# Macaron transformer block on one core: smaller first token pieces, turned weights by copies, a routing sum on another engine

### Which function is being tuned?

```python
x = x + 0.5 * ffn0(layernorm(x))      # local attention in windows of 128, plus routed attention
x = x + latent_attention(layernorm(x))   # 16 heads of 8, causal, rotary
x = x + 0.5 * ffn0(layernorm(x))
x = x + 0.5 * experts(layernorm(x))
x = x + dense_attention(layernorm(x))    # 16 heads of 8, among the 16 sequences at one position
x = x + 0.5 * experts(layernorm(x))
```

### Which lines change?

Line numbers in the fences of the order are those of each version's own file.

**f1l.** Only the three straight results are multiplied (24 products in place of 40). ScalarE copies 128 x 384 to `weff` and signals; VectorE then makes results 3 and 4 out of 0 and 1 by eight column operations of 128 x 16, and GpSimd clears their other columns at the start of the stage.

```diff
-                    for n in range(5):
+                    for n in range(3):
                         for p in range(AH // 2):
...
-                    nc.scalar.copy(weff[:, 0:4], ps_s[:, 0])
-                    nc.scalar.copy(weff[:, 4], ps_s[:, 1, 0])
+                    nc.scalar.copy(weff[:, 0:3], ps_s[:, 0, 0:3]).then_inc(weff_sb, 1)
...
+                if at(i, NT + 2) and weff is not None:
+                    dve.wait_ge(weff_sb, 1)
+                    dve.wait_ge(turned_clear, 1)
+                    for t in range(2):
+                        straight, turned = (weff[:, k].rearrange("p (h d) -> p h d", h=AH) for k in (t, 3 + t))
+                        for d in range(4, AD, 2):
+                            nc.vector.tensor_scalar(turned[:, :, d:d + 1], straight[:, :, d + 1:d + 2], -1.0, None, ALU.mult)
+                            nc.vector.tensor_copy(turned[:, :, d + 1:d + 2], straight[:, :, d:d + 1])
```

```diff
-                    for part in range(3):
-                        route_dots(B - 1, part)
+                    route_dots(B - 1, 0)
...
+                if i == B and q == 3 and n == UQ - 1:
+                    dve.wait_ge(S["dot_step"], 8 * (B - 1) + 1)
+                    nc.vector.tensor_reduce(dots[:, :, TPB * (B - 1):TPB * B], prod[:], X_AX, ALU.add)
```

```diff
+        BOUNDS = (0, 8, 24, 44, 64)
+        STATS_IN = {-3: 1, -2: 2, -1: 3}
+        MATH_IN = {-3: 1, -1: 2, 0: 3}
...
-                for n in range(PARTS):
-                    act.dma_start(y[:, part(n)], source.rearrange(RUNS, p=P)[:, part(n)]).then_inc(x_in[n], 16)
+                load_part(act, 0)
...
                 sp.dma_start(ones8[:], w["ones8"]).then_inc(S["w_in"], 16)
+                load_part(sp, 1)
...
                 load_weights(sp)
+                for n in range(2, PARTS):
+                    load_part(sp, n)
...
-                if part_behind(i) in range(1, PARTS):
-                    deviation(part_behind(i))
...
+                if k == 12 and part_of(MATH_IN, i):
+                    deviation(part_of(MATH_IN, i))
...
+            def part_stats(n, k):
+                size = BOUNDS[n + 1] - BOUNDS[n]
+                over = 4 if n == 1 else 16
+                if k == 0:
+                    dve.wait_ge(x_in[n], 16)
+                    nc.vector.nop(nofuse=True)
+                if k < over:
+                    part_tiles(n, range(BOUNDS[n] + size * k // over, BOUNDS[n] + size * (k + 1) // over))
...
             def place(i, u, q, n):
                 k = 4 * q + n
+                if part_of(STATS_IN, i):
+                    part_stats(part_of(STATS_IN, i), k)
+                m = part_of(MATH_IN, i)
+                if m == 1 and k == 5:
+                    part_math(m, range(4))
+                if m and m > 1 and k in (2, 5, 7, 10):
+                    part_math(m, ((2, 5, 7, 10).index(k),))
+                if m and k == 14:
+                    part_math(m, (4,))
...
-                if part_behind(i) in range(1, PARTS):
-                    part_stats(part_behind(i))
```

More of the change, by code:

```diff
@@ L467, in _ @@
             nc.gpsimd.memset(ones[:], 1.0).then_inc(filled, 1)
+            if weff is not None:
+                nc.gpsimd.memset(weff[:, 3:5], 0.0).then_inc(turned_clear, 1)
             def body(i, u, d, r):
@@ L550, in body @@
                     pe.wait_ge(sub_ready, NT)
-                    for n in range(5):
+                    for n in range(3):
                         for p in range(AH // 2):
-                            last = nc.tensor.matmul(ps_s[:, n // 4, n % 4, 2 * AD * p:2 * AD * p + 2 * AD], wdT[:, n % 3, p, :],
+                            last = nc.tensor.matmul(ps_s[:, 0, n, 2 * AD * p:2 * AD * p + 2 * AD], wdT[:, n, p, :],
                                                     up2[:, n].rearrange("p s d -> p (s d)"), start=True, stop=True)
@@ L696, in body @@
                         rows = slice(64 * s, 64 * s + 64)
[L697 to L702, removed]
-                    last.then_inc(up_ready, 1)
+                        last = nc.vector.tensor_copy(up2[rows, :, s], wup[rows])
+                    last.then_inc(up_ready, 1)
+                if at(i, NT + 2) and weff is not None:
[6 more added lines that the diff above has]
+                            nc.vector.tensor_copy(turned[:, :, d + 1:d + 2], straight[:, :, d:d + 1])
                 if at(i, E0):
@@ L1250, in batches, with load_part, part_of @@
                 body(i, i % 2)
-        PARTS = 4
-        NPART = NT // PARTS
+        BOUNDS = (0, 8, 24, 44, 64)
+        PARTS = len(BOUNDS) - 1
+        STATS_IN = {-3: 1, -2: 2, -1: 3}
+        MATH_IN = {-3: 1, -1: 2, 0: 3}
         x_in = [A.sem(f"x_in{n}") for n in range(PARTS)]
         def part(n):
-            return slice(NPART * n, NPART * n + NPART)
-        def part_behind(i):
-            return i + 4 if isinstance(i, int) and i < 0 and not latent else None
+            return slice(BOUNDS[n], BOUNDS[n + 1])
+        def load_part(eng, n):
+            eng.dma_start(y[:, part(n)], source.rearrange(RUNS, p=P)[:, part(n)]).then_inc(x_in[n], 16)
+        def part_of(table, i):
+            return table.get(i) if isinstance(i, int) and not latent else None
         PV_AT = {2: 0, 4: 1, 6: 3, 8: 2}
@@ L1843, in make_xn @@
             def make_xn(b, tiles=range(TPB)):
-                if not latent and isinstance(b, int) and b * TPB % NPART == 0 and tiles[0] == 0:
-                    act.wait_ge(S["shift_ready"], b * TPB // NPART + 1)
+                if not latent and isinstance(b, int) and b * TPB in BOUNDS and tiles[0] == 0:
+                    act.wait_ge(S["shift_ready"], BOUNDS.index(b * TPB) + 1)
                 if past(b, 1):
@@ L1870, in _, with part_tiles, part_math @@
             ch = Chain(dve, S["n_step"])
-            def part_stats(n):
+            def part_tiles(n, tiles):
+                for j in tiles:
+                    last = nc.vector.bn_stats(stats[:, j], y[:, j])
+                if tiles[-1] == BOUNDS[n + 1] - 1:
+                    ch.step(last)
+            def part_math(n, steps):
                 p = part(n)
[L1874 to L1877, removed]
@@ L1891, in _ @@
             else:
-                part_stats(0)
+                dve.wait_ge(x_in[0], 16)
+                nc.vector.nop(nofuse=True)
+                part_tiles(0, range(BOUNDS[1]))
+                part_math(0, range(5))
                 dve.wait_ge(S["w_in"], W_IN)
```

27 lines of the change are left out of this document (17 added, 10 removed).

### Where does the old version spend its time?

The page is one execution under the profiler, slowest core; times in us unless marked ns, Lnnn a source line. Parts: engine busy times, 40 slices in busy tenths (PEclk is TensorE's granted clock), DMA queues, the critical chain, the costliest instruction groups (busy, mean ns, idle before and its releaser), DMA issues. The chain is left out here.

```text
span 3156.8 us, 72883 instructions
## 1 busy us (share of the span) xinstructions
PE 2729.0 (86%) x24406; PEld 1826.4 (58%) x24406; DVE 2288.7 (73%) x6052; ACT 1825.7 (58%) x3760; POOL 1591.3 (50%) x1872
## 2 busy tenths in 40 slices
PE   7999998999599999999788999899895369998874
PEld 4777887777233333333477888677773135555652
DVE  5998775888489988887488777699782267775741
ACT  3777664555156666666477666455551148786521
POOL 1222323876447766664322232577555356662555
PEclk9999998999689999999899999899995569998875
DMA  4000000000233333331000000000063346553532
GB/s 112 1 0 1 1 0 1 1 0 1 74 82 82 82 82 77 76 75 41 14 0 0 1 1 0 1 1 0 18 158 69 81 124 151 143 140 92 145 91 30
DMA packets 155616, 161.59 MB, mean 51 GB/s; under 512 B 42001, under 2 KB 133905, under 8 KB 154641
## 3 DMA queue, kind: packets, MB, share of 16 engines
q1 hardware_dynamic: 145616, 146.90, 18.7%
q0 software_dynamic: 9216, 7.87, 1.9%
q10 hardware_dynamic: 576, 4.19, 0.3%
HBM read 83.24 MB, written 74.60 MB: 50 GB/s over the span
## 5 line engine op out<-in xcount | busy, mean ns | idle before, releaser
L1938 DVE CUSTOM_DVE_ANT_0 la_ps<-la_ps,la_tri 128x512 f32<-128x512 f32 (+3 forms) x1024 | 481.5, 514 | 93.6 <-PE la_ps L1484 86.6
L1762 ACT ACTIVATE la_prob<-la_ps 128x512 f32<-128x512 f32 x640 | 373.8, 602 | 240.2 <-PE la_ps L1495 233.2
L475 POOL TENSOR_TENSOR f2l_prob<-f2l_prob,f2l_rec 128x512 f32<-128x512 f32 x128 | 133.0, 1060 | 330.6 <-DVE f2l_rec L673 330.6
L475 POOL TENSOR_TENSOR f1l_prob<-f1l_prob,f1l_rec 128x512 f32<-128x512 f32 x128 | 133.0, 1060 | 328.5 <-DVE f1l_rec L673 328.5
L1484 PE MATMUL la_ps<-la_ks,la_qs 48*128 48x512 bf16 (+3 forms) x1024 | 255.0, 317 | 47.2 <-DVE la_mx L1938 29.2
L1350 POOL TENSOR_SCALAR_AFFINE_SELECT la_prob<-la_prob 128x512 f32<-128x512 f32 x256 | 159.3, 634 | 208.9 <-ACT la_prob L1762 208.6
L1495 PE MATMUL la_ps<-la_qs,la_ks 50*128 50x512 bf16 (+3 forms) x1024 | 241.4, 308 | 5.2 <-ACT la_prob L1762 2.2
L1936 DVE TENSOR_REDUCE ca_mx<-ca_ps 128x4 f32<-128x512 f32 x256 | 173.7, 687 | 90.9 <-PE ca_ps L1484 89.6
L1495 PEld LDWEIGHTS la_ps<-la_qs,la_ks 50*128 50x128 bf16 x1024 | 66.9, 94 | 234.7 <-ACT la_prob L1762 163.1
L1762 ACT ACTIVATE ca_prob<-ca_ps 128x512 f32<-128x512 f32 x256 | 152.1, 602 | 85.0 <-PE ca_ps L1495 85.0
L1527 PE MATMUL la_ps_o<-la_prob,la_v 128*32 128x512 f32 (+3 forms) x2048 | 196.0, 456 | 0.0
(11 more groups left out here) (539 smaller groups left out, 7977.8 us busy)
## 6 DMA issues: line engine op xcount, KB each, us to landing
stack_image<-la_parts SPq DMA_DIRECT2D x192, 128.0 KB, 2.4
stack_image<-ca_parts SPq DMA_DIRECT2D x192, 128.0 KB, 2.4
la_qs<-stack_image SPq DMA_DIRECT2D x64, 192.0 KB, 3.6
la_ks<-stack_image SPq DMA_DIRECT2D x64, 192.0 KB, 4.4
ca_qs<-stack_image SPq DMA_DIRECT2D x64, 192.0 KB, 3.5
ca_ks<-stack_image SPq DMA_DIRECT2D x64, 192.0 KB, 4.5
gather_table<-fw_wqkv SPq DMA_DIRECT2D x16, 256.0 KB, 2.4
gather_table<-m_pr SPq DMA_DIRECT2D x32, 128.0 KB, 2.3
```

The lines of the kernel that those rows point to most:

```text
L475: nc.gpsimd.tensor_tensor(pr[:, g], pr[:, g], rc[:, g].rearrange("p (h o) -> p h o", o=1).broadcast_to([P, PAIRS, P]), ALU.mult).then_inc( ...
L1762: nc.scalar.activation(prob[q % 2][:, n], ps2[n % 2][:], ACT.Exp, scale=SM).then_inc(S["p_sb"], 1)
L1938: last = nc.vector.tensor_tensor_reduce(bank[:, col:col + width], bank[:, col:col + width], tri[:, T - width:T], 1.0, -BIG, ALU.add, ALU.m ...
```

### How fast was the old version?

| what | value |
|---|---|
| median of 3 runs | 3169.9 us (3168.26 to 3171.17) |
| the profiled execution, its own time | 3158.49 us |
| its span, first to last instruction | 3156.8 us |
| mean granted TensorE clock | 0.91 of 2.4 GHz |
| PE busy | 2729.0 us, 86% |
| DVE busy | 2288.7 us, 73% |
| ACT busy | 1825.7 us, 58% |
| POOL busy | 1591.3 us, 50% |

### Did it help?

Run time went down by 0.57%.

The changed kernel takes 3148.0 us (median of 20 runs, 3140.03 to 3160.26), the kernel before 3167.7 us (20 runs, 3151.83 to 3173.11). The ratio of all runs is 0.9943, with a 95% interval of 0.9932 to 0.9954: 18.1 us less (14.6 to 21.5); the two medians alone differ by 19.7. Forecast were 25.5 us less, 3144.4 us, in a range of 3137 to 3157. The direction and the range held; the forecast gain is 7.4 us larger than the measured one. The profiled execution took 3140.03 us, the one before 3158.49.

What follows compares the result with a forecast made beforehand. No one engine bounds the whole; the change touches idle time at stage borders. Terms 7.8 + 3.1 + 7.8 + 4.6 + 5.7 - 3.5 = 25.5 us, so 3169.9 - 25.5 = 3144.4 us, range 3137 to 3157.

Steps and rivals of the forecast that it cites:

- Turned weights: End of the first local attention: 24 products instead of 40, plus eight column operations, save net 7.8 us (3.7 to 9.6).
- Routing sum: End of the latent attention: one VectorE sum replaces seven GpSimd additions, saving 3.1 us (2.5 to 3.3).
- Start: Start of the dense attention: smaller first piece and earlier weights let TensorE start 7.8 us sooner (6.6 to 8.6).
- rival of the late weights: Dense attention's start: the last small weight still lands at 2509.7, losing the 7.8 us; 3152.2 us, chance 0.16.
- Filling: Dense attention's first steps: removed ScalarE waits for VectorE's statistics save 4.6 and 5.7 us, with 3.5 us back.
- The first: Filling: TensorE's wait for ScalarE before batch 2's projection, held by the second statistics block, goes: 4.6 us.
- The second: Filling: the gap from first full step to first exponentiation, held by the third statistics block, goes: 5.7 us.
- The price on VectorE: Filling: 20 statistics and 14 small operations inserted among VectorE's maxima give back 3.5 us (nothing to 7.4).
- the first rival: Filling: VectorE hides nothing, every insertion delays a score bank and 20.0 us return; 3160.9 us, chance 0.08.
- a sign of being wrong: Filling: maxima followed by small operations of over 1 us, with TensorE waiting for the score bank.
- the third rival: Dense attention's filling: fewer stalls raise the clock earlier, 6 us more gained, giving 3138.4 us; chance 0.06.

Runs made afterwards that it cites:

- e4: The whole change measured once more, against the kernel before on the same chip: ratio 0.9935 (0.9919 to 0.9952), 20.6 us less.
- e1: The kernel before with only the turned weights by copies added: ratio 0.9982 (0.9966 to 0.9999) to the kernel before, 5.7 us less.
- e2: The kernel before with only the last routing products summed on VectorE: ratio 0.9982 (0.9965 to 0.9999) to the kernel before, 5.7 us less.
- e9: The changed kernel with the last piece's statistics and the second and third math moved one step later: ratio 0.9932 (0.9913 to 0.9950) to the kernel before.
- e10: The changed kernel with both the products in the next stage's start and the later statistics: ratio 0.9908 (0.9887 to 0.9928) to the kernel before.
- e3: The kernel before with only the dense attention's new pieces, loads and spread statistics: ratio 0.9957 (0.9942 to 0.9972) to the kernel before, 13.6 us less.
- e5: The changed kernel with turned-weight products, copy and column operations moved to the next stage's start: ratio 0.9898 (0.9877 to 0.9920) to the kernel before, 32.3 us less.
- e7: The changed kernel with four equal pieces loaded from ScalarE's queue as before, statistics still spread: ratio 0.9942 (0.9928 to 0.9957) to the kernel before.
- e8: The changed kernel with eight repeated projections filling TensorE's wait for the stack's first load: ratio 0.9938 (0.9920 to 0.9955) to the kernel before.

### Why the prediction came out as it did

**Turned weights: 7.8 predicted, 6.5 measured** (12.9 to 14.4 us in seven profiles of this code, mean 13.7; 19.6 to 20.9 in four of the old, mean 20.2). The mechanism was right, one term was mis-sized: "at 12 records per us at full clock [...] the 24 that stay (48 records) take 4.0 us". A window of 1 us also counts the records that run in from the window before: of the 12, only 9 start in it, 0.11 us apart and 0.26 us long each. By the row above 48 records take 5.43 us, 8.8 per us, with the clock at 1.00 up to their end; and in e4 and e1, where the clock fell earlier, 6.73 and 6.79. So the term was 1.4 us short. The other parts stood: the column operations took 0.75 (0.8 predicted). The Trainium skill (VectorE: DVE Perf Modes, the section on the TRN2 errata) holds that many small VectorE operations each pay a fixed latency. The trace agrees in the duration, 0.17 us each; but the next one starts after 0.08, so the eight do not take the 1.4 us of strict succession.

**Routing sum: 3.1 predicted, 3.2 measured,** in every profile that has it. VectorE's sum took the 1.22 us of the earlier trace rows and began 0.04 us after the products.

**Start: 7.8 predicted, 7.7 measured.** The first piece landed 4.37 us after its issue (4.35 predicted), and the tokens bind, as forecast. The rival of the late weights is out.

**Filling: 4.6 + 5.7 - 3.5 predicted.** The first is 4.5: the third batch's projection comes 0.55 us after the first score products in place of 5.08. The second is 5.1: the fourth batch's copy follows the first full step by 1.1 us, where the four profiles of old pieces have 5.7 to 6.8. The price on VectorE is 2.9 us (3.5 predicted), if steps at one clock are compared. In e2, at 0.50, the old step of 25.1 us less those 4.5 makes 20.6; e9, at 0.50 and without the insertions, has 20.6; the change, at 0.50 and with them, 23.5. At 0.58 and 0.59 the first profile of before (24.2 less 4.5) and e10 come to 19.6 to 19.7, and e1, at 0.71, to 18.9; by this reckoning about 1 us of the change's step, against the first profile of before, belongs to its lower clock, for which the prediction had no term. Three of the fourteen small operations took 1.12 to 1.15 us, where the others took 0.16 to 0.47; the one at 2546.02 ends with the GpSimd operation of 2545.94. The Trainium skill (SBUF — State Buffer, Who interferes with whom) has the lock: whichever of the two starts second waits for the whole of the other. The trace agrees, so the first rival's mechanism is there, and is met seldom. Behind the operation at 2559.38 TensorE waits 1.25 us for its bank (2561.17), which the prediction had named as a sign of being wrong; one such wait did not decide.

**What no term had:** 3.2 us in the first full batch, 20.0 us in place of 22.7 to 23.4, where it runs at 0.97 to 1.00 from its start. The five profiles that do so throughout (the change, e3, e4, e5, e7) all have 20.0; the seven that start it at 0.50 have 22.7 to 24.1. What raised the clock there is not shown. Its first 6 us before, for comparison:

```profile
2576.80:2582.80 6.00, 4.68 (x27) 2.28 (x28) 3.68 (x7) 3.80 (x9) 0.00 (x0) 0.50 0.43 98
```

That is the third rival, "filling quickens", half as large as I had priced it, on top of the forecast.

**The sum.** The places give 6.5 + 3.2 + 7.7 + 9.0 = 26.4 us by the means over the profiles, against 25.5 predicted. That the two sums lie so close is partly luck: the first place is 1.3 us short, the filling 2.2 us over, by the clock that no term had. The ratios give 18.1 (14.6 to 21.5) and, in e4, 20.6 (15.2 to 25.7). So each place is right within 2.5 us, and still 6 to 8 us of the sum do not arrive; nor do the ratios tell the change from e7, though e7 is 7.4 us slower at one place. This is not the rule: summed over each run's own profile (with the stage behind the local attention), against the means of the old profiles, the places lie inside the ratio's interval in e1 to e3 and e5 to e10 (31.8 for 32.3 us in e5, 31.2 for 29.1 in e10, 19.1 for 18.4 in e7), at its edge in e4 (25.9), and above it in the change alone. The stretch that could hide them is the latent attention: in seven profiles behind the shortened end it took 732.6 to 740.0 us, mean 736.1, in four behind the old end 725.6 to 739.1, mean 732.8, and in e5 and e10 726.3 and 736.4. A difference of 3 us between groups that scatter by 14 settles nothing. Whether the missing part is chance in TensorE's clock, or whether shorter borders cost clock elsewhere, stays open.

Ahead of its terms the prediction took the profiled execution's distance to the median as the same for both kernels. That cost little: by the 20 runs it was 9.2 us before and 8.0 after. What it did not ask is in which stage the distance lay. By the table 7 to 10 us of it lay, before, in the latent attention (725.6 us against a mean of 732.8 to 736.1); in the profile of the change that stage was not short (737.0), so that the two distances are alike is chance.

### What carries over to other kernels?

Idle time at the border of a stage can be predicted from single rows, if each chain is followed to the transfer or engine that ends last: two of the three borders here came within 0.1 us, and the third missed by 1.3 because a rate was read from overlapping records. Look at several profiles to see which stretches scatter: the dense attention's ten batches behind the sixth took 220.4 to 220.5 us in all thirteen, the latent attention 725.6 to 740.0 with TensorE's granted clock, so judge a small change at its places and by many runs. Compare a step before and after at one granted clock; what e8, e9 and e10 took off one step of the filling came back in the next, each time at a lower clock, and whether the moved work or the clock took it there is not shown. And before work at a border is shortened, look for the same engine's wait behind the barrier: there the 24 products that were left cost 2.9 us at most, in place of 7.6.

### What did the runs show of the hardware that was not expected?

TensorE's records showed the narrow products (16 columns, float32) as unbroken work, yet the granted clock fell to 0.50 under them in the profiles of before, e1 and e4, at their end in the change, and in e5 it was 0.50 throughout:

```profile
529.50:539.50 10.00, 9.96 (x47) 9.99 (x48) 4.10 (x10) 0.00 (x0) 8.15 (x9) 0.50 0.01 2
```

9.96 of 10 us busy at the 1.2 GHz level. The products of 512 columns in e8 filled their 10 us as well, and the mean granted clock there was 0.84. One narrow product takes 0.23 us at 1.00 (5.43 / 24) and 0.43 at 0.50 (10.39 / 24).

A stage with one and the same program took 725.6 to 740.0 us from execution to execution, with busy times on VectorE, ScalarE and GpSimd that agree within 1.2 us in the seven profiles read for this; what differs is TensorE's granted clock, 0.92 in the shortest and 0.89 in the longest.
